# Reordering the opening of a one-core transformer chain: first batch ahead of the second, value projections moved, split loads

**Profiler page.** One profiled execution on the slowest core, in us unless ns is written; L12 is line 12 of the kernel. 1 busy time (PEld: TensorE's weight loads), 2 busy tenths in 40 slices (PEclk: granted clock), 3 DMA queues, 4 the chain that ended last, 5 costly groups with the idle time before them and its releaser, 6 DMA issues.

```text
span 1283.1 us, 18625 instructions
## 1 busy us (share of the span) xinstructions
PE 1011.9 (79%) x6184; PEld 416.6 (32%) x6185; DVE 930.7 (73%) x1420; ACT 765.3 (60%) x1563; POOL 210.8 (16%) x207
## 2 busy tenths in 40 slices
PE   6688888888888888888888887359999382968990
PEld 2212222222222222222222223345666271545660
DVE  6888888888888888888888884725555469373334
ACT  2267788777777878787877775324444451531333
POOL 7300000000000000000000000351222223054562
PEclk9589999999999999999999998559999785878995
DMA  4479910000000000000000001911111210001433
GB/s 139 159 190 214 158 32 13 10 4 13 13 1 14 13 11 3 14 13 1 14 13 1 1 1 42 319 59 28 36 33 34 72 35 1 1 29 36 120 88 99
DMA packets 76818, 66.59 MB, mean 52 GB/s; under 512 B 9387, under 2 KB 66112, under 8 KB 76744
## 3 DMA queue, kind: packets, MB, share of 16 engines
q1 hardware_dynamic: 70647, 53.91, 17.5%
q0 software_dynamic: 6096, 11.71, 3.1%
HBM read 34.93 MB, written 33.04 MB: 53 GB/s over the span
## 4 chain that ended last, share of the span: by engine, by line
PE 49%; ACT 19%; DVE 17%; issue 8%; POOL 4%; DMA 2%; SPq 1%; DVEq 0%; POOLq 0%; ACTq 0%
PE PVp L743 19%; ACT E L1121 15%; PE ST L733 10%; DVE mx L1407 7%; PE SM L864 6%; PE SM L1035 3%; POOL xslots L584 3%; PE ST L1045 2%; PE SM L691 2%; DVE XS L1488 1%; PE PVp L881 1%; ACT PVs L1100 1%; ACT Q L1114 1%; DVE U L1646 1%; DVE stats L1473 1%
## 5 line engine op out<-in xcount | busy, mean ns | idle before, releaser
L1407 DVE TENSOR_REDUCE mx<-SM 128x1 f32<-128x1024 f32 x512 | 608.7, 1221 | 97.7 <-PE SM L691 92.9
L1121 ACT ACTIVATE E<-ST 128x512 f32<-128x512 f32 x1024 | 539.6, 601 | 147.8 <-PE ST L733 147.8
L733 PE MATMUL ST<-Q,KG 64*128 64x512 bf16 x1024 | 315.2, 383 | 61.8 <-ACT E L1121 30.5
L691 PE MATMUL SM<-KG,QG 64*128 64x512 bf16 x1024 | 331.1, 392 | 9.5 <-DVE mx L1407 8.7
L743 PE MATMUL PVp<-E,Vw 128*32 128x512 f32 x2048 | 273.7, 606 | 33.9 <-ACT PVs L1100 20.6
L584 POOL DMA_INDIRECT xslots<-XI,idx x64 | 63.5, 993 | 835.0 <-DVE idx L1560 816.3
L733 PEld LDWEIGHTS ST<-Q,KG 64*128 64x128 bf16 x1024 | 73.8, 94 | 370.8 <-ACT E L1121 312.7
L691 PEld LDWEIGHTS SM<-KG,QG 64*128 64x128 bf16 x1024 | 73.0, 94 | 65.4 <-DVE mx L1407 55.3
L743 PEld LDWEIGHTS PVp<-E,Vw 128*32 128x32 f32 x2048 | 41.4, 108 | 114.1 <-ACT E L1121 93.8
L1642 DVE TENSOR_TENSOR A<-SM,B 128x512 f32<-128x512 f32 x39 | 27.0, 692 | 69.5 <-PE SM L864 69.5
L1227 ACT ACTIVATE A<-A 128x512 f32<-128x512 f32 x39 | 24.6, 632 | 78.3 <-DVE A L1642 78.3
(11 more groups left out here) (311 smaller groups left out, 1109.3 us busy)
## 6 DMA issues: line engine op xcount, KB each, us to landing
xslots<-XS SPq DMA_DIRECT2D x4, 2064.0 KB, 34.8
xslots<-XS SPq DMA_DIRECT2D x1, 3096.0 KB, 11.6
QG<-qrows SPq DMA_DIRECT2D x64, 48.0 KB
KG<-krows SPq DMA_DIRECT2D x64, 48.0 KB
XE<-xslots SPq DMA_DIRECT2D x39, 64.5 KB, 1.8
VF<-xslots SPq DMA_DIRECT2D x16, 129.0 KB, 2.3
orows<-XS POOLq DMA_DIRECT2D x4, 512.0 KB, 7.6
W1A<-in_W1a SPq DMA_DIRECT2D x8, 256.0 KB, 6.7
```

Of the source, the lines that this page charges most:

```text
L691: ins = pe.matmul(SM[n % 2][:, C * h:C * (h + 1)], QG[g % GB][r, P * qt:P * (qt + 1)], KG[g % GB][r, aa % 2, C * h:C * (h + 1)], start=Tru ...
L733: pe.matmul(bank[:], KG[g % GB][r, aa % 2, P * k:P * (k + 1)], Q2[p % 2][r, :], start=True, stop=True).then_inc(st_ready, 1)
L1121: act.activation(E[s % NE][:, aa, :], ST[n % 3][:], ACT.Exp).then_inc(st_taken, 1)
L1407: dve.reduce_max(mx[p % 2][:, m // 4, aa:aa + 1], SM[n % 2][:], AX).then_inc(sm_taken, 1)
```

**Starting point.**

- median of 3 runs: 1282.84 us (1278.05 to 1283.1)
- profiled execution, its own time: 1284.92 us
- profiled execution, span: 1283.1 us
- TensorE matmul, busy: 1011.9 us (79%)
- VectorE, busy: 930.7 us (73%)
- ScalarE, busy: 765.3 us (60%)
- GpSimd, busy: 210.8 us (16%)
- row maxima (VectorE, line 1407), 512 of them: 608.7 us, 1221 ns each

**Task.**

```python
q = (x @ Wq).reshape(b, s, 2 * H, hd)          # hd = 4, H = 16
k = (x @ Wk).reshape(b, s, 2 * NUM_KV_HEADS, hd)
v = (x @ Wv).reshape(b, s, NUM_KV_HEADS, 2 * hd)
q = rope(q).transpose(0, 2, 1, 3) * scaling
k = rope(k).transpose(0, 2, 1, 3)
scores = jnp.einsum('bhqd,bhkd->bhqk', q, k)
probs = jax.nn.softmax(scores, axis=-1)
w = probs[:, :, 0] - lam * probs[:, :, 1]
attn = jnp.einsum('bhqk,bhkd->bhqd', w, v)
...
x = _layernorm(x + attn_out)      # then an expert layer, a mixer and a second expert layer
```

**Modification.**

- The first x chunk is loaded ahead of the identity matrix, and the cosine and sine tables are issued from ScalarE's queue in place of SyncE's.
- TensorE transposes the two chunks of batch 0, projects their queries and keys (steps 0 to 3), and then turns to the other two chunks and steps 4 to 7. ScalarE copies the last two transposed chunks after step 2 of its loop.
- The value projections leave the place ahead of the scores: chunk `c` is projected behind lone unit 4c + 3.
- The eight loads of the first group signal two semaphores, one for each four; unit 0 waits for the first four and unit 1 for the rest. The instructions and the bytes are otherwise the same.

```diff
--- before.py
+++ after.py
@@ -301,6 +301,7 @@
     rows_stored = sem("rows_stored")
 
     kq_loaded = [sem(f"kq_loaded{u}") for u in range(GB)]
+    half_loaded = [sem(f"half_loaded{i}") for i in range(2)]
     sm_ready, sm_taken = sem("sm_ready"), sem("sm_taken")
     m_hi, tm_ready = sem("m_hi"), sem("tm_ready")
     st_ready, st_taken = sem("st_ready"), sem("st_taken")
@@ -370,12 +371,10 @@
             sp.dma_start(X[:, TPC * c:TPC * (c + 1), :],
                          a["x"].rearrange("b (t p) d -> p (b t) d", p=P)[:, TPC * c:TPC * (c + 1), :]).then_inc(in_x[c], 16)
 
+        load_x(0)
         sp.dma_start(ident[:], a["ident"]).then_inc(in_id, 16)
-        load_x(0)
         for j, n in enumerate(("Wq", "Wk")):
             sp.dma_start(wqkv[:, j, :], a[n]).then_inc(in_w, 16)
-        sp.dma_start(cosT[:], a["cos"]).then_inc(in_tab, 16)
-        sp.dma_start(sinT[:], a["sin"]).then_inc(in_tab, 16)
         for c in range(1, NC):
             load_x(c)
         for j, n in ((2, "Wv"), (3, "Wo")):
@@ -397,7 +396,7 @@
                 for src, dst in ((qrows, QG[u][RH * aa:RH * aa + MAXROW, :]),
                                  (krows, KG[u][RH * aa:RH * aa + MAXROW, aa % 2, :])):
                     sp.dma_start(dst, src.rearrange("k (g a d) t -> k g a d t", a=4, d=HD)[:, bass.ds(g, 1), aa]
-                                 .rearrange("k g d t -> k (g d) t")).then_inc(kq_loaded[u], 16)
+                                 .rearrange("k g d t -> k (g d) t")).then_inc(kq_loaded[u] if g else half_loaded[aa // 2], 16)
 
         for j in range(NC):
             store_rows(j)
@@ -649,33 +648,45 @@
         pe.wait_ge(pv_zeroed, 1)
 
         pe.wait_ge(in_id, 16)
-        for c in range(NC):
+        def turn_x(c):
             pe.wait_ge(in_x[c], 16)
             for k in range(TPC):
                 ins = pe.transpose(BK[c][:, P * k:P * (k + 1)], X[:, TPC * c + k, :], ident[:])
             ins.then_inc(xT_ready, 1)
 
-
-        pe.wait_ge(w2_ready, 1)
-        pe.wait_ge(xT_copied, NC)
-        for j in range(2 * NC):
+        def project_qk(j):
             c, w = divmod(j, 2)
+            pe.wait_ge(xT_copied, NC if j > 4 else c + 1)
             if j >= 4:
                 pe.wait_ge(qk_taken, j - 3)
             for y in range(2):
                 ins = pe.matmul(BK[2 * (j % 4) + y], wq2[:, 2 * w + y, :], XT[:, C * c:C * (c + 1)],
                                 start=True, stop=True)
             ins.then_inc(qk_ready, 1)
-        pe.wait_ge(in_wo, 32)
-        for c in range(NC):
-
-            pe.wait_ge(qk_taken, 2 * NC)
+
+        def project_v(c):
             for k in range(TPC):
                 t = TPC * c + k
                 ins = pe.matmul(BK[4 + c][:, P * k:P * (k + 1)], XT[:, P * t:P * (t + 1)], wqkv[:, 2, :],
                                 start=True, stop=True)
             ins.then_inc(v_ready, 1)
 
+        for c in range(2):
+            turn_x(c)
+        pe.wait_ge(w2_ready, 1)
+
+        pe.wait_ge(xT_copied, 2)
+        for j in range(4):
+            project_qk(j)
+
+        pe.wait_ge(qk_taken, 2)
+        for c in range(2, NC):
+            turn_x(c)
+        for j in range(4, 2 * NC):
+            project_qk(j)
+        pe.wait_ge(in_wo, 32)
+        pe.wait_ge(qk_taken, 2 * NC)
+
         def max_scores(n, h):
 
             p, m = divmod(n, UNITS)
@@ -683,8 +694,10 @@
             aa = AA[m % 4]
             qt = QH * half + m // 4
             if h == 0:
-                if m == 0 and half == 0:
-                    pe.wait_ge(kq_loaded[g % GB], 128 * (g // GB + 1))
+                if m < 2 and half == 0 and g == 0:
+                    pe.wait_ge(half_loaded[aa // 2], 64)
+                if m == 0 and half == 0 and g:
+                    pe.wait_ge(kq_loaded[g % GB], 128 * (g // GB + (1 if g % GB else 0)))
                 if n >= 2:
                     pe.wait_ge(sm_taken, n - 1)
             r = slice(2 * RH * (aa // 2), 2 * RH * (aa // 2 + 1))
@@ -747,6 +760,8 @@
         for n in range(UNITS + LEAD):
             for h in range(2):
                 max_scores(n, h)
+            if n % 4 == 3 and n < 4 * NC:
+                project_v(n // 4)
         pe.wait_ge(const_set, 2)
         pe.wait_ge(v_copied, NC)
         shifted_queries(0)
@@ -1066,11 +1081,19 @@
     @block.scalar
     def _(act):
         chain = Chain(act, act_step)
-        for c in range(NC):
+        act.dma_start(cosT[:], a["cos"]).then_inc(in_tab, 16)
+        act.dma_start(sinT[:], a["sin"]).then_inc(in_tab, 16)
+
+        def take_xT(c):
             act.wait_ge(xT_ready, c + 1)
             act.copy(XT[:, C * c:C * (c + 1)], BK[c]).then_inc(xT_copied, 1)
 
+        for c in range(2):
+            take_xT(c)
         for j in range(2 * NC + 1):
+            if j == 3:
+                for c in range(2, NC):
+                    take_xT(c)
             if j < 2 * NC:
                 c, w = divmod(j, 2)
                 act.wait_ge(rot_ready, j + 1)
```

**Predicted.** The opening was taken to be set by one line: store batch 0, load the first group, first row maximum. A 4.4 us gain minus 2 us loss made about 2.4 us, hence 1280.4 us, between 1274.5 and 1284.5 us.

**Effect.** The edit hardly moved the run time (+0.23%).

| | before | after |
|---|---|---|
| median | 1283.09 us (20 runs, 1278.05 to 1285.78) | 1285.89 us (20 runs, 1282.22 to 1288.17) |
| ratio after / before | | 1.0023, 95% interval 1.0014 to 1.0031 |
| span of the profiled execution | 1283.1 us | 1283.9 us |
| first copy of shifted queries starts (ScalarE, in the profiled execution) | 69.19 us | 71.94 us |

What follows compares the result with a forecast made beforehand.

Steps and rivals of the forecast that it cites:

- The parts of batch 0 are stored to DRAM at full DMA share: Opening: four stores of 3.1 MB take 9 us at about 345 GB/s; first load issued near 34 us, 2.5 us gained.
- The eighth load goes out near 39.5 us and lands near 42 us: Opening, loads of the first group: the eighth, issued at 41.98 us before, goes out near 39.5 us, lands near 42 us.
- Unit 1, the first that needs all eight loads, starts near 42.3 us: Lone maxima: unit 1 starts near 42.3 us instead of 46.7 us, 4.4 us gained in all.
- A chunk of values takes 1.4 us of TensorE: Value projections among the lone maxima: each chunk takes about 1.4 us of TensorE.
- Each hole 1.2 us, 5 us in all, if the clock stays low: Lone maxima: at clock 0.50 each of four value chunks holds VectorE up some 1.2 us, 5 us in all.
- The fuller TensorE may raise the clock, so only 2 us are lost: Lone maxima: fuller TensorE may raise the clock sooner, nearly closing the holes at full clock; loss counted as 2 us.
- The way to the slower side that the prediction named: Opening: clock stays low, all four holes cost 1.4 us and the stores gain only 1 us, giving 1286 us.

**Why the prediction was wrong.**

The forecast was 1280.4 us (1274.5 to 1284.5 us), 2.4 us faster; the kernel went from 1283.09 to 1285.89 us, 2.8 us slower. **The main cause is the place of the value projections.** Among the lone maxima (the row maxima of the first 20 units, which stand ahead of the main loop; a unit is a 128x1024 tile of scores) TensorE ran at half clock for most of the time and had hardly any room. The four chunks of value projections opened holes of 1.74, 1.67, 1.22 and 1.24 us, 5.9 us in all, in VectorE's maxima, which set the pace. With the values put back ahead of the scores and all else of the change kept, the kernel took 1280.43 us, 2.5 us below the 1282.98 us of the kernel before in that session; with the values alone moved in the kernel before it took 1289.01 us, 6.0 us above.

- *The parts of batch 0 are stored to DRAM at full DMA share, and the first of the loads that read them back for the scores goes out near 34 us: right.* It was issued at 34.39 us in place of 36.57 us. GpSimd's constants held the first store back, as before (23.61 against 23.72 us), and over 26 to 29 us the DMA engines moved 340 GB/s.
- *The eighth load goes out near 39.5 us and lands near 42 us: right.* It went out at 39.80 us and landed at 42.34 us. VectorE's rotations ended at 38.6 us, later than the 37 us that I gave, but ahead of the data.
- *Unit 1, the first that needs all eight loads, starts near 42.3 us, a gain of 4.4 us: too large.* Its maximum began at 43.46 us, a gain of 3.2 us. 42.3 us is when TensorE could begin; at half clock it needs 1.03 us to fill a unit, and I compared its start with VectorE's start before.
- *A chunk of values takes 1.4 us of TensorE: wrong.* It took 2.07 us. In the trace of the kernel before, the row for the values, 5.46 us, holds 24 records, and a float32 matmul makes two, so it was three chunks of 1.8 us and not four of 1.4 us. The Trainium skill, in "FP8 and Floating Point Precision", section "TensorE Precision Notes", says that true float32 takes four passes through the array; an estimate from that page, with each of 128 columns taken as one clock, is 4 x 128 / 1.2 GHz = 0.43 us for a value matmul at half clock. The 0.52 us measured for one (2.07 / 4) are above it, and the measurement decides.
- *Each hole 1.2 us, 5 us in all, if the clock stays low: right in kind, 15% short.* It was 5.9 us. The chain of waits gives the size of a hole: while VectorE takes two maxima (2.35 us), TensorE needs 1.03 us for the unit ahead of the chunk, 2.00 us for the chunk and 1.02 us for what VectorE waits for behind it, 4.05 us in all, and 4.05 - 2.35 = 1.7 us. At full clock, with the values projected twice, it was 0.60 + 1.09 + 0.60 = 2.29 us, less than the 2.35 us, and there was no hole.
- *The fuller TensorE may raise the clock, so only 2 us are lost: this is the step that failed, and it turned the sign.* The profile before had half clock in this stretch (0.50 over 50 to 55 us), no row was given for a rise, and it cut the one negative term to less than half. The clock rose once, near 55 us, and was back at 0.50 by 59 us. With the first three holes at the 1.74 us of the half clock the four would have been 6.5 us (an estimate), so the rise gave back 0.6 us and not 3 us. Where the value matmuls were spread singly behind the units, TensorE had work for 20.00 of 20.00 us (45 to 65 us), and its granted clock was 0.50 throughout. The Trainium skill, in "TensorE: Matmul & The Clock Gate", section "What's actually happening", says that the clock is set by how busy the array has recently been. By busy time as the trace counts it, that stretch does not agree, while 40 us of the main loop at 87% busy ran at 1.00. What decides was not tested: behind float32 value projections alone the clock rose (0.50 over 37 to 39 us, 0.90 over 39 to 41 us, with the values put back ahead), and near 55 us in the changed kernel it rose behind a value chunk among score matmuls.

The forecast, 2.4 us faster, and the kernel, 2.8 us slower, are 5.2 us apart, and three terms make 5.1 us of it: 3.0 us for the discount of the clock (5 us of loss counted as 2), 0.9 us for holes larger than forecast, and 1.2 us for the gain of unit 1. Without the discount alone the forecast would have been 4.4 - 5 = 0.6 us slower; with all three put right, 3.2 - 5.9 = 2.7 us slower. The way to the slower side that the prediction named, 1286 us, came close to the measured time by luck in one part: the low clock and holes of 1.4 us were nearly so, but a store gain of only 1 us was not (it was 2.2 us); in its place the gain was short by 1.2 us, chiefly the 1.03 us in which TensorE fills unit 1.

That the low clock makes the holes was shown by projecting the values twice, first in the idle time ahead of the scores: the clock was then 1.00 from 41 to 49 us, the chunk in that stretch took 1.16 us in place of 2.08 us, and its hole of 1.74 us was gone. That is one execution, but its own later chunks, at half clock, left 1.74 and 1.24 us as in the changed kernel. That it is not the burst of four matmuls was shown by spreading the 16 matmuls singly: 0.46 us idle before each maximum, 1287.84 us.

Why did the old place cost less? The values stood there from 38.33 to 44.93 us, but beside the loads: the eighth was issued at 41.98 us and, if it took the 2.54 us that it took after the change, landed near 44.5 us (an estimate), so the values held the first unit back by about 0.4 us. They had also raised the clock (1.00 over 45 to 47 us), and TensorE then filled the first two units in 0.59 us, where at half clock, with the values alone moved, it took 1.06 us. So the old place cost next to nothing. With the new order TensorE had nothing to do from 29.8 to 39.5 us and again from 40.5 to 42.4 us, waiting for loads, and with the values put back it projected them from 36.16 to 41.5 us, in that time. The change freed that time and then put the work where there was none.

What is open: how the remaining 2.5 us gain divides between the order of the batches, the queue of the tables and the half-group loads was not separated. Part of it depends on the execution: in the trace of the kernel before with the values alone moved, the first load went out at 34.43 us, as early as with the new order.

**What to carry to other kernels.**

Work taken off the critical line has to go where its engine is idle at that time, at the clock that it has there. A stretch with 1.03 us of TensorE in every 1.18 us has hardly any room, even if another engine sets its pace. Before moving work, look for waits on transfers in the new order: those are the free places. And when the one negative term of a sum rests on a clock, price it at the clock that the rows show.

**What the runs showed of the hardware.**

- While TensorE did nothing but float32 value projections from 36.16 us, its granted clock was 0.50 over 37 to 39 us and 0.90 over 39 to 41 us. A stretch of single value matmuls between score matmuls, with no gap at all, stayed at 0.50 for 20 us. I had not expected a full busy row and half clock together for so long.
- The first projections differ between executions of the same order: the first four records took 1.97 us in one and 3.70 us in another, while the granted clock read 1.00 in both. In the quick one everything up to the first maximum came about 2 us earlier.
- Stores moved 340 GB/s at a DMA share of 1.00, against 259 GB/s at 0.75 when they waited for the rotations: the rate followed the share within 2%.
